# A graph layer and a mixture of experts in one kernel: the handover between its two stages rearranged

### What is the reference?

```python
x = x + _L0_gnn_ref(_layernorm(x), adj, W, b)                    # relu of the normalised adjacency times a linear map
x = x + _L0_ffn_ref(_layernorm(x), ...)                           # shared MLP and 4 small experts, top 2
x = x + _L1_gnn_ref(_layernorm(x), adj, nodemask, W, b)
x = x + _L1_ffn_ref(_layernorm(x), router_w, w1, b1, w2, b2)      # below

def _moe(tokens, router_w, w1, b1, w2, b2):
    logits = tokens @ router_w.T
    probs = softmax(logits)
    rw, re = top_k(probs, 2)
    rw = rw / maximum(rw.sum(-1, keepdims=True), 1e-12)
    combine = zeros((N, E)).at[arange(N)[:, None], re].set(rw)
    out = tokens
    for e in range(E):
        h = gelu(tokens @ w1[e] + b1[e], approximate=False)
        y = h @ w2[e] + b2[e]
        out = out + combine[:, e:e + 1] * y
    return out
```

### Which lines change?

Five edits. The bias buffer is no longer cleared by GpSimd: its two parts lie in rows 0 and 1, and the bias matmul reads these two rows alone. SyncE writes only the first rank's fillers between the stages; the second rank's are written when its loads come to the second rank, in the middle of the second stage. The last pair's scatters go out rank by rank, with a semaphore for each, and the first load waits for rank 0's alone. ScalarE splits the four quarters of the weights within the last step of the first stage, and VectorE subtracts the first quarter there, ahead of the router's choices; the other three stay behind the first table. Buffers are laid out anew for this, and the loaded weights share their place with the low part.

```diff
@@ buffers
-        mstage = keep("mstage", [P, E1 * WC], fp32, S)
-        w1h = keep("w1h", [P, E1 * WC], f32r, S)
...
-        w1l = keep("w1l", [P, E1 * WC], f32r, S)
...
+        w1l = kc("w1l", [P, E1 * WC], f32r)
+        mstage = w1l[:, :].bitcast(fp32)
+        w1h = kc("w1h", [P, E1 * WC], f32r)
+        scratch = [kc(n, [P, NJ, E1]) for n in ("ends_before", "jumps")]
@@ SyncE
             sp.wait_ge(counts_ready, 1)
-            for r in range(2):
+
+            def fill_up(r):
                 for row in loaded(mybir.EngineType.SP, cnt_i, r * E1, E1, E1 * CAP):
                     sp.dma_start(routed[r][bass.ds(row, P), :], fillers).then_inc(padded, 16)
-            for s in range(2):
-                sp.wait_ge(scattered[s], (PAIRS // 2 + 1) * 2 * T * 16)
+
+            fill_up(0)
+            sp.wait_ge(scattered[0], (PAIRS // 2 + 1) * 2 * T * 16)
+            sp.wait_ge(scattered[1], PAIRS // 2 * 2 * T * 16)
+            sp.wait_ge(last_scattered[0], T * 16)
             sp.wait_ge(x3_stored, (PAIRS + 1) * 16)
             sp.sem_inc(a_done, 1)
-            sp.wait_ge(m_clear, 1)
             sp.wait_ge(mb_kept, 2 * 16)
-            for i, row in enumerate((0, LOW_ROW)):
+            for i, row in enumerate((0, 1)):
                 sp.dma_start(b1r[row:row + 1, :].bitcast(fp32), bias_parts[i].rearrange("(a e) n -> a (e n)", a=1)).then_inc(m_loaded, 16)
-            sp.wait_ge(padded, 2 * R * 16)
+            sp.wait_ge(padded, (R + E1) * 16)
...
+            def second_rank():
+                fill_up(1)
+                sp.wait_ge(padded, 2 * R * 16)
+                sp.wait_ge(last_scattered[1], T * 16)
+                sp.wait_ge(table_ready, 2)
+
             sp.wait_ge(table_ready, 1)
-            over_units(sp, load_unit, lambda: sp.wait_ge(table_ready, 2))
+            over_units(sp, load_unit, second_rank)
@@ ScalarE
+            def weights_high(h):
+                quarter = E1 // 4
+                act.wait_ge(mw_loaded[h], 16 * 2 * quarter)
+                cols = slice(h * quarter * WC, (h + 1) * quarter * WC)
+                nc.scalar.activation(w1h[:, cols], mstage[:, cols], ACT.Copy).then_inc(mw_hi, 1)
...
                 if B:
                     for m in range(2):
                         high(f"S1m{m}", b, hh[:, m, :], ACT.Relu)
+                if last:
+                    weights_high(0)
+                    weights_high(1)
                 if B or D_:
                     act.wait_ge(shift_ready, val(b, 1, 1))
                     nc.scalar.activation(ch["ex"][:, :, :], ch["key"][:, :, :], ACT.Exp).then_inc(exp_ready, 1)
+                if last:
+                    weights_high(2)
...
                     nc.scalar.activation(ch["pr"][:, 0:T, :], ch["w"][:, 0:T, :], ACT.Exp).then_inc(exp2_ready, 1)
+                if last:
+                    weights_high(3)
...
             over_steps(act, step)
 
-            quarter = E1 // 4
-            for h in range(4):
-                act.wait_ge(mw_loaded[h], 16 * 2 * quarter)
-                cols = slice(h * quarter * WC, (h + 1) * quarter * WC)
-                nc.scalar.activation(w1h[:, cols], mstage[:, cols], ACT.Copy).then_inc(mw_hi, 1)
@@ VectorE
+            def weights_low(h):
+                quarter = E1 * WC // 4
+                dve.wait_ge(mw_hi, h + 1)
+                cols = slice(h * quarter, (h + 1) * quarter)
+                V.tensor_tensor(w1l[:, cols], mstage[:, cols], w1h[:, cols].bitcast(fp32), ALU.subtract).then_inc(mw_ready, 1)
+
             def step(k):
                 a, b, c, d, nxt = k, ago(k, 1), ago(k, 2), ago(k, 3), ago(k, -1)
                 A, B, C_, D_ = active(a), active(b), active(c), active(d)
+                if k[1] == 0 and k[2] == STEPS - 1:
+                    weights_low(0)
                 chain = choices(b, d, B, D_) if B or D_ else iter(())
...
             make_table(0)
 
-            quarter = E1 * WC // 4
-            for h in range(4):
-                dve.wait_ge(mw_hi, h + 1)
-                cols = slice(h * quarter, (h + 1) * quarter)
-                V.tensor_tensor(w1l[:, cols], mstage[:, cols], w1h[:, cols].bitcast(fp32), ALU.subtract).then_inc(mw_ready, 1)
+            for h in range(1, 4):
+                weights_low(h)
 
             V.sem_inc(slot_used, U)
@@ GpSimd
                 s = slot(n, 2)
+                if n[1] == 0 and n[2] == PAIRS - 1:
+                    for i in range(2):
+                        for t in range(T):
+                            G.indirect_dma_start(out=routed[i], out_offset=bass.IndirectOffsetOnAxis(ap=idx[s][:, i, t:t + 1], axis=0),
+                                                 in_=pay[s][:, t, :], in_offset=None).then_inc(last_scattered[i], 16)
+                    return
...
             over_steps(pool, step)
-            pool.wait_ge(mask_ready, PAIRS)
-            G.memset(b1r[:, :].bitcast(fp32), 0.0).then_inc(m_clear, 1)
             send((None, 0, PAIRS - 1))
@@ TensorE
-                    mm(o, ones_r[:, 0:P], b1r[:, bass.ds(e * D + w * E1 * D, D)], start=True, stop=False)
+                    mm(o, ones_r[0:2, 0:P], b1r[0:2, bass.ds(e * D + w * E1 * D, D)], start=True, stop=False)
```

More of the change, by code:

```diff
@@ L124, in build @@
         cnt_f = keep("cnt_f", [P, 4 * R])
+        pay = [keep(f"pay_{s}", [P, T, ROW]) for s in range(2)]
+        idx = [keep(f"idx_{s}", [P, 2, T], i32) for s in range(2)]
         stage_stack = ExitStack()
@@ L147, in build @@
         xo = ka("xo", [P, T, D])
-        pay = [ka(f"pay_{s}", [P, T, ROW]) for s in range(2)]
+        xnB = ka("xnB", [P, T, D])
+        xThB, xTlB = ka("xThB", [P, KD, PT], f32r), ka("xTlB", [P, KD, PT], f32r)
         x = [ka(f"x_{s}", [P, T, D]) for s in range(RING)]
@@ L156, in build @@
         ThA, TlA = ka("ThA", [P, T, D], f32r), ka("TlA", [P, T, D], f32r)
-        xnB = ka("xnB", [P, T, D])
-        xThB, xTlB = ka("xThB", [P, KD, PT], f32r), ka("xTlB", [P, KD, PT], f32r)
         hh, hl = ka("hh", [P, 4, PT], f32r), ka("hl", [P, 4, PT], f32r)
@@ L176, in build @@
         idx_f = ka("idx_f", [P, 2, T])
-        idx = [ka(f"idx_{s}", [P, 2, T], i32) for s in range(2)]
         A.close()
@@ L193, in build @@
         isel = [kc(f"isel_{u}", [P, UT, 2], i32) for u in range(U)]
-        S = ExitStack()
-        keep("leaving", [P, 8 * E1 * P], fp32, S)
-        mstage = keep("mstage", [P, E1 * WC], fp32, S)
-        w1h = keep("w1h", [P, E1 * WC], f32r, S)
-        B = ExitStack()
-        scratch = [[keep(n, [P, NJ, E1], fp32, B) for n in ("ends_before_0", "jumps_0")]]
-        B.close()
-        w1l = keep("w1l", [P, E1 * WC], f32r, S)
-        S.close()
         g = [kc(f"g_{u}", [P, UT, ROW]) for u in range(U)]
@@ L209, in build @@
         ysb = [kc(f"ysb_{u}", [P, UT, D]) for u in range(U)]
-        scratch.append([kc(n, [P, NJ, E1]) for n in ("ends_before_1", "jumps_1")])
+        w1l = kc("w1l", [P, E1 * WC], f32r)
+        mstage = w1l[:, :].bitcast(fp32)
+        w1h = kc("w1h", [P, E1 * WC], f32r)
+        scratch = [kc(n, [P, NJ, E1]) for n in ("ends_before", "jumps")]
         C.close()
@@ L236, in build @@
         scattered = [sem(f"scattered{s}") for s in range(2)]
+        last_scattered = [sem(f"last_scattered{r}") for r in range(2)]
         x3_stored = sem("x3_stored")
@@ L248, in build @@
         out_full, y_ready, sel_ready = sem("out_full"), sem("y_ready"), sem("sel_ready")
-        dve_setup, act_steps, a_done, m_clear, b_steps, mb_steps = (sem(n) for n in ("dve_setup", "act_steps", "a_done", "m_clear", "b_steps", "mb_steps"))
+        dve_setup, act_steps, a_done, b_steps, mb_steps = (sem(n) for n in ("dve_setup", "act_steps", "a_done", "b_steps", "mb_steps"))
         mask_turned, mask_loaded, held = sem("mask_turned"), sem("mask_loaded"), sem("held")
@@ L509, in step @@
                 A, B, C_, D_ = active(a), active(b), active(c), active(d)
+                last = k[1] == 0 and k[2] == STEPS - 1
                 if k[1] == 0 and k[2] == 0:
@@ L1014, in make_table @@
             def make_table(r):
-                ends_before, jumps = scratch[r]
+                ends_before, jumps = scratch
                 b_step(V.tensor_tensor(ends_before[:, :, :], cst[:, C_J:C_J + NJ].unsqueeze(2).to_broadcast([P, NJ, E1]),
```

### What did one profiled run look like?

How to read it: one execution, slowest core, us unless ns; L and a number is a source line. 1 busy time by engine, 2 the same in 40 slices (tenths; PEclk the granted TensorE clock), 3 DMA queues, 4 the chain that set the end, 5 groups by cost and what they waited for, 6 DMA issues and landing times. The chain is left out here.

```text
span 2261.2 us, 47625 instructions
## 1 busy us (share of the span) xinstructions
PE 2013.2 (89%) x14401; PEld 1840.7 (81%) x14402; DVE 1390.6 (61%) x4465; ACT 1251.5 (55%) x2742; POOL 1126.1 (50%) x959
## 2 busy tenths in 40 slices
PE   3899998999999999899999999983799999999997
PEld 2788888888888888788888888873799898989897
DVE  5577777787778777777777777766433333333332
ACT  3566665666656665666656665542454555545454
POOL 2134454444544445444554445346466666666666
PEclk9999999999999999999999999995899999999998
DMA  4001122111211112111211112005566666666664
GB/s 140 29 29 48 48 76 67 48 48 49 90 53 48 49 59 83 49 48 48 77 66 48 48 55 78 29 29 184 113 108 105 111 106 108 105 106 108 102 112 59
DMA packets 155367, 167.74 MB, mean 74 GB/s; under 512 B 19290, under 2 KB 146848, under 8 KB 155170
## 3 DMA queue, kind: packets, MB, share of 16 engines
q0 software_dynamic: 51776, 67.69, 16.5%
q1 hardware_dynamic: 101828, 96.57, 15.0%
q10 hardware_dynamic: 1568, 1.09, 0.2%
HBM read 76.57 MB, written 90.80 MB: 74 GB/s over the span
## 5 line engine op out<-in xcount | busy, mean ns | idle before, releaser
L1136 POOL DMA_INDIRECT out<-ysb,isel x272 | 421.9, 1551 | 254.2 <-ACT ysb L638 190.9
L1081 POOL TENSOR_TENSOR rs<-vp,minus_half 128x4 f32<-128x4 f32 (+1 forms) x128 | 170.7, 1333 | 707.7 <-DVE vp L687 608.9
L1100 POOL DMA_INDIRECT routed<-pay,idx x256 | 250.0, 977 | 77.1 <-issue 73.7
L1045 DVE TENSOR_TENSOR hTl<-bank,hTh 128x512 fp32r<-128x512 f32 x136 | 94.1, 692 | 241.0 <-ACT hTh L630 241.0
L1040 DVE TENSOR_TENSOR gTl<-bank,gTh 128x512 fp32r<-128x512 f32 x136 | 94.1, 692 | 207.0 <-ACT gTh L620 207.0
L665 DVE SCALAR_TENSOR_TENSOR hl<-bank,hh 128x512 fp32r<-128x512 f32 x192 | 128.4, 680 | 130.1 <-ACT hh L455 130.0
L1377 PE MATMUL bank<-b1r,ones_r 128*128 x544 | 179.6, 330 | 30.7 <-issue 27.6
L638 ACT ACTIVATE ysb<-bank,wsel 128x256 f32<-128x256 f32 x272 | 114.0, 470 | 145.3 <-PE bank L1167 145.3
L678 DVE BATCH_NORM_STATS2 st<-x 128x6 f32<-128x256 f32 x512 | 177.3, 406 | 1.6 <-DMA x<-in_x 1.5
L625 ACT ACTIVATE hf<-bank 128x512 f32<-128x512 f32 x136 | 81.3, 598 | 170.1 <-PE bank L1167 170.1
L1165 PE MATMUL bank<-w1h,gTh 128*128 x544 | 157.2, 289 | 0.0
(11 more groups left out here) (247 smaller groups left out, 7040.0 us busy)
## 6 DMA issues: line engine op xcount, KB each, us to landing
g<-routed SPq DMA_DIRECT2D x272, 130.0 KB, 2.7
out<-xo SPq DMA_DIRECT2D x32, 512.0 KB
adj<-in_adj SPq DMA_DIRECT2D x31, 512.0 KB, 6.4
x<-in_x SPq DMA_DIRECT2D x31, 512.0 KB, 5.4
out<-ysb,isel POOLq DMA_INDIRECT x272, 3.9
routed<-cst SPq DMA_DIRECT2D x32, 130.0 KB, 2.4
routed<-pay,idx POOLq DMA_INDIRECT x256, 4.0
mstage<-in_w SPq DMA_DIRECT2D x16, 256.0 KB, 5.4
```

The lines of the kernel that those rows point to most:

```text
L1081: G.tensor_tensor(rs[q][:, 0:cols], vp[q][:, 0:cols], minus_half[:, 0:cols], ALU.pow).then_inc(pow_ready[q], 1)
L1100: G.indirect_dma_start(out=routed[i], out_offset=bass.IndirectOffsetOnAxis(ap=idx[s][:, i, t:t + 1], axis=0), in_=pay[s][:, t, :], in_offs ...
L1136: G.indirect_dma_start(out=out, out_offset=bass.IndirectOffsetOnAxis(ap=isel[u][:, i, 0:1], axis=0), in_=ysb[u][:, i, :], in_offset=None, ...
```

### How long did it take before?

| | before |
|---|---|
| median of 3 runs | 2260.03 us (2259.2 to 2263.7) |
| the profiled execution, its own time | 2263.0 us |
| its span in the profile | 2261.2 us |
| TensorE busy | 2013.2 us (89%) |
| VectorE busy | 1390.6 us (61%) |
| ScalarE busy | 1251.5 us (55%) |
| GpSimd busy | 1126.1 us (50%) |
| mean granted TensorE clock | 0.969 |

### What was predicted before the run?

The prediction took one chain on VectorE and SyncE to bound the kernel between the stages, with TensorE standing still. Its terms, -3.5 - 2.2 + 0.5 = -5.2 us, gave 2254.8 us, range 2249 to 2264 us.

### What happened to the run time?

The kernel now needs 6.4% more time.

| | before | changed |
|---|---|---|
| median | 2260.32 us (2259.2 to 2263.7, 4 runs) | 2401.89 us (2400.3 to 2414.46, 4 runs) |
| ratio | | 1.0636, 95% interval 1.0613 to 1.0659 |
| span in the profile | 2261.2 us | 2398.5 us |
| granted TensorE clock | 0.969 | 0.971 |

What follows compares the result with a forecast made beforehand.

Steps and rivals of the forecast that it cites:

- The bias matmul on two rows: Second stage, bound by TensorE: 544 matmuls of 330 ns reading 2 rows instead of 128 should take the same time.
- a rival: Second stage: two-row matmuls among full ones break weight-load pipelining, 50 ns on each of 544, 27 us, ending at 2282 us; slower 0.16.
- The memset's price: Between the stages: VectorE's small L792 lasted 3.66 us during GpSimd's 3.53 us memset, neighbours 0.2; about 3.5 us go.
- The early quarter of the subtraction: Before the router's choices: one of four subtractions, 2.2 us, moves into VectorE's idle time; ends some 0.5 us after choices could start.
- The last link of the handover: Between the stages: slots are released and the first gathered load issued, at 1586.56, only when VectorE's subtractions end at 1585.88.
- SyncE's shorter list: Between the stages: eight fillers instead of sixteen, half the scatters awaited; SyncE waits some microseconds earlier, worth nothing by itself.

### Why was the prediction wrong?

The forecast was 2254.8 us, 5.2 us under the kernel before; measured were 2401.89 us, 142 us over it. The main cause is one step.

**The bias matmul on two rows was taken to cost the same, and costs 0.27 us more each.** The prediction held that a matmul that streams the same columns takes the same time whatever rows it reads, and put the 544 bias matmuls down as nothing in its sum. As a rival it named the right mechanism, that such a matmul among full ones breaks the pipelining of weight load and matmul, but priced it at 50 ns on each of 544, that is 27 us; the second stage, bound by TensorE, became 146.9 us longer, 146.9 / 544 = 0.27 us each. With nothing but the bias part of the change put into the kernel before, it took 2413.6 us against 2263.4; with everything but the bias part it took 2259.6 against the same. The cost does not lie in the two-row matmul itself: with the same 544 placed two by two, so that TensorE passed from full rows to two rows and back 272 times, the kernel took 2320.8 us, and the second stage was 70.1 us longer, 0.26 us for each passage, about half the loss. It is the passage between row counts. It depends on which: reading 64 rows cost as much as reading two (2404.3 us), reading 96 cost the second stage nothing (671.5 us against 671.9), in one run each. In the timeline the passage is three gaps: 0.21 us from the start of a full matmul to that of the part-row one, 0.31 us from there to the next full one, and 0.22 us to the one behind that, where 0.12 us is the rule. That is 0.39 us more, of which part fell into time in which TensorE had been idle. At both changes the weights began to load only when their own matmul started, where among full rows they began 0.11 us ahead of it. TensorE counts as busy through all this (its share rose from 89% to 91%), so the shares hide it; the spacing of the starts shows it.

The Trainium skill, TensorEngine Tiling (Array Packing), Key Properties under Tiling Modes, says that a change of tiling mode drains TensorE, and the same part lists modes of 128, 64 and 32 rows. The traces agree in this: 96 rows, which only the full mode can hold, cost nothing beside 128, while 64 and two rows, which a smaller mode can hold, cost the gaps on both sides. The mode itself is in no trace.

**The rows before the change could not show the price.** The group of the bias matmul had a mean of 330 ns against 284 to 289 of its neighbours, all marked 128*128. That surplus belongs to the one bias matmul of two that follows transposes (0.36 us at 1650.04), and was there with full rows. No matmul of that kernel read under 128 rows of its operands; only the copies into 16 columns were marked otherwise (128*16), and they leave the rows alone. So the price was a guess in size, and the chance of 0.16 for slower and an upper bound of 2264 us were too narrow for an effect that would act 544 times on the bounding engine, where each 0.1 us is 54 us.

**The memset's price was right.** GpSimd's memset of 3.53 us had stretched a small instruction of VectorE to 3.66 us, and 3.5 us were to go. With the memset gone and else only the bias matmul changed, the handover from the last router matmul to the second stage's first transpose was 3.46 us shorter (33.12 us against 36.58).

**The early quarter of the subtraction was right.** In the change one of VectorE's four weight subtractions ran in its idle time ahead of the router's choices, and was to push them back by 0.5 us. They started 1555.78 - 1551.80 = 3.98 us after the router matmul where they had started 3.62 us after it: 0.36 us.

**The last link of the handover was the wrong one.** The prediction held that the first gathered load waited for VectorE's subtractions, which ended 0.68 us before it was issued, and that SyncE's shorter list would be worth nothing by itself. The sum was -5.2 us. For VectorE's own chain it was right: from the router matmul to the end of the last subtraction 33.12 us passed before (up to 1585.88) and 27.77 us after, 5.35 us less. But the handover got shorter by 8.7 us (27.87 against 36.58), because the loads had not waited for that chain. SyncE's waits in the kernel before name what it stood for:

```profile
SPq L323 <- DMA routed<-cst: 1.4, 1, 1.4
```

That is the landing of the sixteen fillers, whose issue alone took 11.55 us, up to 1582.50. Behind it SyncE passed its wait for the slots (L280 is the increment that stands right behind this wait) and read the table:

```profile
L280 SPq EVENT_SEMAPHORE  x1: 17/17/17, 1585.0 to 1585.0; - x1
...
L284 SPq TENSOR_LOAD <-tab_i x1: 660/660/660, 1585.2 to 1585.2; - x1
```

So already in the kernel before the slots counted as released 0.9 us before VectorE's subtractions ended. With eight fillers and half of the last scatters to wait for (no run has one without the other) the loads went out at 1576.05, though the subtractions ended only at 1572.95 + 6.62 = 1579.57. The increment that releases the slots stands behind the subtractions in the program, and still did not wait for their end. That these ended just before the issue of the loads, 0.68 us, was chance. After the change it is TensorE that waits for the last subtraction (it starts at 1579.67), and this is where the early quarter pays. The Trainium skill, VectorE: DVE Perf Modes, section on two Vector instructions with no wait between them, says that a semaphore operation is handled by the sequencer alone; the 3.5 us between issue and end agree.

**What the handover gave back was small beside the loss.** All of the change but the two-row matmul, with the memset still in its place, was 0.16% faster (0.02% to 0.29%), with the handover 5.7 us shorter. With the memset moved behind the scatters the gain was 0.14% (0.03% to 0.25%), with the handover 5.2 us shorter, as the bias rows then came late.

### What carries over to other kernels?

Between full matmuls, keep a bias matmul on as many rows as keeps it in their mode, with zeros in the rows not used (here 96 did as well as 128), or set part-row matmuls side by side, since the passage and not the matmul is paid. Look for the row count in the mark of a matmul's shape, and measure its cost by the starts of its neighbours, up to the second one behind it: the busy share counts the gap as work. When two things end shortly before an engine goes on, ask its own waits, and when each was passed, which of them it was.

### What did the hardware show that was not expected?

- A matmul of 2 or 64 rows among matmuls of 128 rows costs 0.39 us more at the 2.4 GHz level of TensorE's clock (granted clock 1.00 from 1640 to 1700 us): 0.09 us before it, 0.19 us behind it and 0.10 us behind the next full one. At the 1.2 GHz level (granted clock 0.50 from 1581 to 1587 us) it was more, as the first product of the changed kernel's second stage shows:

```profile
1584.31 0.41 PE L1190 MATMUL bank<-w1h,gTl 128*128 x1
1584.66 0.58 PE L1400 MATMUL bank<-b1r,ones_r 2*128 x1
1585.16 0.58 PE L1188 MATMUL bank<-w1h,gTh 128*128 x1
1585.55 0.41 PE L1189 MATMUL bank<-w1l,gTh 128*128 x1
```

  There it is 1.24 us for three steps, where full matmuls started every 0.21 us: 0.60 us more.
- The weight load of two rows took 183 ns in the mean, that of 128 rows 192 ns. The Trainium skill, TensorE: Matmul & The Clock Gate, section LDWEIGHTS (loading the stationary operand), says that the time of a weight load goes by columns and not by rows; the two numbers agree but for 9 ns.
- A memset of GpSimd of 3.53 us held up some instructions of VectorE and not others. A scalar operation lasted 3.66 us in one kernel and a copy 3.14 us in another, where 0.2 us are usual, and both went on to the memset's end. Two reductions that started 0.2 and 0.3 us into the memset took their usual 0.19 and 0.18 us, and three weight subtractions beside it 6.62 us, as without it. What parts the two kinds was not tried.
